# An attention and feed-forward kernel: stores of the new rows, late loads and a new order on every engine

## The chip, the cores and the metric

The kernel runs on one core of a Trainium2 chip. The time is device microseconds of one execution, the median of three runs; the profile is of one further execution. The engines are PE (matrix products and transposes), DVE, ACT, POOL, and SP, which only issues DMAs. Each runs its own instructions in the order written, and they wait for each other by semaphores.

## The reference, cut to what matters

There are B = 4 sequences of T = 256 tokens with D = 256 features. Queries (8 heads of 32) and keys and values (4 groups of 32) are made from x, normalised and rotated by position. The new keys and values are written into a cache of blocks of 16 tokens at places that a table of 257 blocks gives; then each token attends to the last 128 positions of its sequence, read back through the table. The result goes through an output matrix and an 8-bit quantised linear layer, and is added to x. A second layer follows: a linear map with a low-rank adapter chosen per sequence, then a shared feed-forward path with ReLU and an expert path weighted by the top two of eight gates, and again a residual.

```python
k_blocks = k_blocks.at[blk, :, off, :].set(k.transpose(0, 2, 1, 3))
v_blocks = v_blocks.at[blk, :, off, :].set(v.transpose(0, 2, 1, 3))
k_all = k_blocks[block_tables]...
scores = jnp.where(allowed[:, None, None, :, :], scores, -jnp.inf)
w_q = jnp.clip(jnp.round(weight / w_scale), QMIN, QMAX).astype(jnp.int8)
x_q = jnp.clip(jnp.round(x / x_scale), QMIN, QMAX).astype(jnp.int8)
acc = jnp.einsum('bnd,od->bno', x_q.astype(jnp.int32), w_q.astype(jnp.int32))
```

## The kernel before, in words

The tokens are cut into 8 tiles of 128 (m = 0 to 7; batch b = m // 2). Only a window of 128 old positions and the 256 new ones matter in each sequence, so the kernel builds a small table in memory, `kv_rows`: 1,024 rows of new keys and values (256 floats each, keys in the first half of a row and values in the second), and behind them 576 rows taken from the old blocks.

**Head.** SP issues the loads in this order (lines 285 to 300): constants, a table, the turned tokens of the batches, masks, adapters, the first part of `w_rest`, the quantised layer's weight `w_i`, the bias, the second part of `w_rest`, and, once the old blocks are in, the plain tokens `x_tok` (L300). POOL computes angles and fetches the old blocks (L349). PE makes keys and values (`keys_values`, L1116 to 1123) for batches 0, 1, 2, then the row products (L1135 to 1140: which table row each position belongs to), then batch 3, then queries. ACT copies each batch out of PSUM (`kv_copies`), and, after the root of the keys' variance (L552), turns the old blocks around (`old_part`, L548). SP stores them to `kv_rows` (L303), waits for `act_kv`, and stores the new rows in two halves of the tiles, keys and values together, as DVE finishes the keys (L309). DVE in the meantime makes masks from the row products (L841 to 851), normalises and rotates the keys (L854 to 885), multiplies the masks (L899) and derives the index list (L900 to 908). POOL waits for the index list and for all stores (L382 to 384), and then gathers rows of `kv_rows` for each batch in three pieces (`gather(b, c)`, L394).

**Tiles.** For each tile: `scores` on PE (waits for DVE to have folded the tile before), `fold` on ACT (L609) and DVE (L958), `maximum` (L965), `exps` on ACT (L619), `normalise` on DVE (L971, L972), `turn_probs` on PE (L1114), `turned_probs` on ACT (L627), `older` on POOL (L429: the part that belongs to the older block), `attend` on PE (L1266 to 1275; its second half waits for `older` and for POOL's `value_step`, L421), `output`, `quantise` on DVE (L979 to 985), `turn_rounded`, `int_product`, `residual` (L996, L1000, which reads `x_bias`, the tokens with the bias added by POOL, L374), `turn_x1`, `expert`, `up`, `shared`, `gate`, `gated`, `finished` (L1025). Products pass by helpers, so nearly all of PE's have line 1111 and its transposes 1114.

**Once only.** The queries of batches 0 and 1 are rotated by DVE (`query_step`), those of batches 2 and 3 by POOL (`rotate_scale_q`, L407 to 414, five instructions). The weight of the quantised layer is rounded by DVE (`int_weight`, L932 to 941: maximum, scale, inverse, two products L938, a clip L940), turned by PE and copied by ACT. POOL adds the adapted weights per batch (`adapted_weight`, L390). `outside_sequence` (L950, L952) writes masks for positions beyond the ends.

**Order.** The order in each engine, the PSUM bank of each step and PE's waits are written out by hand as a long list at the end of each engine's part: POOL L433 to 464, ACT L666 to 769, DVE L1027 to 1105, PE L1344 to 1530. All steps wait by counters; an engine stands at the first step whose input is not there, and with it everything behind it.

Of the kernel before, what the change touches and what calls it, by code (L numbers as in the profile page):

```python
# [27 lines left out]
P = 128  # L28
# [46 lines left out]
C_NORM = C_INTS + 2 * B  # L75
POOL_ADDS = (0, 1, 2, 3)
# [15 lines left out]
def build(nc, x, x_turned, k_blocks, v_blocks, w_qkv_in, w_rest_in, w_int, lora, tables, bias_in, consts, out):  # L92
    with ExitStack() as ctx:
# [142 lines left out]
        old_in, old_out, new_out = sem("old_in"), sem("old_out"), sem("new_out")  # L236
# [18 lines left out]
        act_exp, dve_probs, pe_pT = sem("act_exp"), sem("dve_probs"), sem("pe_pT")  # L255
        act_pT, pool_pT, pool_vd = sem("act_pT"), sem("pool_pT"), sem("pool_vd")
# [26 lines left out]
        def _(sp):  # L283
# [12 lines left out]
            sp.dma_start(bias_bc[:, :], dram_view(bias_in, [[0, P], [1, D]])).then_inc(row_in, 16)  # L296

            sp.dma_start(w_rest[:, :, W_O:], rest[:, :, W_O:]).then_inc(wrest_in[1], 16)
            sp.wait_ge(old_in, 32)
            sp.dma_start(x_tok[:, :, :], x.rearrange("b (u p) d -> p (b u) d", p=P)).then_inc(x_in, 16)  # L300

            sp.wait_ge(act_old, 2)
            sp.dma_start(kv_rows[NEW:, :].rearrange("(s o) c -> s o c", o=BLOCK), old_rows).then_inc(old_out, 16)  # L303
            sp.wait_ge(act_kv, 2 * B)
            rows = kv_rows[0:NEW, :].rearrange("(p n) c -> p n c", n=NT)
            for k in range(2):
                sp.wait_ge(dve_k, k + 1)
                tiles = slice(NT // 2 * k, NT // 2 * (k + 1))
                sp.dma_start(rows[:, tiles, :], kv_new[:, tiles, :]).then_inc(new_out, 16)  # L309
# [13 lines left out]
        def _(pool):  # L323
# [24 lines left out]
            for dst, cache in ((old_k, k_blocks), (old_v, v_blocks)):  # L348
                pool.indirect_dma_start(out=dst, out_offset=None, in_=cache.rearrange("n g o d -> n (g o d)"),  # L349
                                        in_offset=bass.IndirectOffsetOnAxis(ap=idx_h[0:B * HB, 0:1], axis=0)  # L350
                                        ).then_inc(old_in, 16)
# [31 lines left out]
            pool.wait_ge(new_out, 16 * 2)  # L383
# [39 lines left out]

            def older(m):
# [39 lines left out]
            adapted_weight(3)  # L464
# [3 lines left out]
        def _(act):  # L468
# [77 lines left out]
            def old_part(k, old):  # L546

                nc.scalar.copy(old_rows[:, :, k * P:(k + 1) * P].rearrange("s o (g d) -> s o g d", g=G),  # L548
                               old.rearrange("s (g o d) -> s o g d", g=G, o=BLOCK)).then_inc(act_old, 1)
# [122 lines left out]
            q_copies(3)  # L672
            adapted_gates()
            adapter_part(0, score_pair[1])
            root_q()
            queries(0, bA)
            first_keys(bB)
            last_keys(bB)
            adapter_part(1, turn_pair)
# [3 lines left out]
            adapter_part(2, spare_pair)  # L683
            keys(1, bT0)
            fold(1, 0)
            fold(1, 1)
            queries(1, bB)
            exps(0, 0, H // 2)
            exps(0, H // 2, H)
            fold(2, 0)  # L690
            fold(2, 1)
            exps(1, 0, H // 2)
# [904 lines left out]
```

## Time and profile before

| | |
|---|---|
| median of 3 runs | 129.36 us (129.12 to 129.6) |
| profiled execution, its own time | 129.06 us |
| its span | 127.3 us |
| PE busy | 106.6 us (84%), 735 products |
| DVE busy | 102.4 us (80%) |
| ACT busy | 85.5 us (67%) |
| POOL busy | 64.3 us (50%) |
| DMA | 9.95 MB, mean 78 GB/s |
| chain that ended last | PE 44%, DVE 29%, DMA 12%, ACT 8% |

Busy shares are of the whole span. A weight load of PE (PEld) overlaps its products. A granted clock of 1.00 is 2.4 GHz and 0.50 is 1.2 GHz.

### The profile page before, as it was taken

The numbers are of one execution on the slowest core, as the hardware profiler recorded it, in microseconds if no ns is written. First come the engines' busy times: TensorE is split into PE (matmuls) and PEld (weight loads), VectorE is DVE, ScalarE is ACT, GpSimd is POOL, SyncE is SP. The second block draws the span as 40 slices with busy tenths as digits, with TensorE's granted clock in tenths as the row PEclk, the third lists the DMA queues.
The fourth block names the chain that finished last, engine by engine and source line by source line (L and its number), as shares of the span: only waits on it lengthen the run. The fifth ranks groups of instructions, "written<-read, shape, count | busy, mean of one in ns | idle before, by whom it ended". The sixth has DMA issues, their size and how long they took to land.

```text
span 127.3 us, 2323 instructions
## 1 busy us (share of the span) xinstructions
PE 106.6 (84%) x735; PEld 74.7 (59%) x735; DVE 102.4 (80%) x230; ACT 85.5 (67%) x271; POOL 64.3 (50%) x69
## 2 busy tenths in 40 slices
PE   6989999992969943159895985999998999999990
PEld 2378988461435431057554464776677687688880
DVE  0896699999967999995979999898969878647652
ACT  2747619996155999808998994979897594434330
POOL 8795970000577899805891799930620360550000
PEclk9999999999689999855999999999999999999999
DMA  3999997554042301000210000000000200200022
GB/s 98 299 364 253 184 295 255 136 199 184 1 117 88 115 9 31 10 5 0 68 58 0 0 5 0 3 0 5 0 0 3 88 0 0 82 0 8 0 82 82
DMA packets 6412, 9.95 MB, mean 78 GB/s; under 512 B 752, under 2 KB 5140, under 8 KB 6292
## 3 DMA queue, kind: packets, MB, share of 16 engines
q1 hardware_dynamic: 5008, 6.99, 17.6%
q0 software_dynamic: 704, 2.16, 6.4%
q10 hardware_dynamic: 688, 0.66, 1.6%
q8 instruction: 6, 0.10, 0.3%
q14 instruction: 6, 0.05, 0.1%
HBM read 7.12 MB, written 2.69 MB: 77 GB/s over the span
## 4 chain that ended last, share of the span: by engine, by line
PE 44%; DVE 29%; DMA 12%; ACT 8%; issue 3%; POOL 1%; SPq 1%; DVEq 0%; POOLq 0%
PE ps_spare L1111 15%; PE ps_turn L1111 12%; PE ps_scores L1111 9%; PE ps_turn L1114 7%; DMA kv_rows<-kv_new 5%; DVE probs L972 5%; DMA xT<-in_x_turned 4%; ACT probs L619 4%; DVE w_i L938 3%; DMA kv<-kv_rows,idx 2%; DVE folded L958 2%; DVE neg_max L965 2%; DVE xT L1000 1%; ACT folded L609 1%; PE ps_spare L1114 1%
## 5 line engine op out<-in xcount | busy, mean ns | idle before, releaser
L619 ACT ACTIVATE probs<-folded,neg_max 128x128 f32<-128x128 f32 x64 | 24.8, 394 | 0.0
L429 POOL TENSOR_SCALAR_AFFINE_SELECT turned<-turned 128x1024 f32<-128x1024 f32 x8 | 8.7, 1094 | 27.7 <-ACT turned L627 27.7
L394 POOL DMA_INDIRECT kv<-kv_rows,idx x12 | 12.1, 1007 | 17.6 <-DMA kv_rows<-kv_new 14.7
L1114 PE MATMUL ps_turn<-cst,probs 128*128 128x128 f32 x64 | 9.6, 299 | 4.6 <-DVE probs L972 4.6
L627 ACT COPY turned<-ps_turn 128x1024 f32<-128x1024 f32 x8 | 8.1, 1012 | 7.6 <-PE ps_turn L1114 7.4
L958 DVE COPY_PREDICATED folded<-cst,ps_scores 128x512 f32<-128x512 uint32 x16 | 11.0, 727 | 2.6 <-ACT folded L609 2.5
L972 DVE TENSOR_TENSOR probs<-probs,rden 128x1024 f32<-128x1024 f32 x8 | 12.5, 1557 | 0.3
L619 ACT ACTIVATION_READ_ACCUMULATOR probs<-folded,neg_max 128x1 f32 x64 | 12.3, 193 | 0.0
L1114 PEld LDWEIGHTS ps_turn<-cst,probs 128*128 128x128 f32 x64 | 7.9, 155 | 7.3 <-issue 6.1
L1111 PE MATMUL ps_scores<-w_qkv,xT 128*128 128x256 f32 x48 | 11.0, 382 | 0.4 <-DMA xT<-in_x_turned 0.4
L1111 PEld LDWEIGHTS ps_scores<-w_qkv,xT 128*128 128x128 f32 x48 | 9.0, 190 | 2.0 <-issue 0.9
L965 DVE TENSOR_REDUCE neg_max<-folded 128x8 f32<-128x1024 f32 x8 | 9.7, 1209 | 0.1
L609 ACT COPY folded<-ps_scores 128x512 f32<-128x512 f32 x16 | 8.9, 586 | 1.2 <-PE ps_scores L1111 1.1
L390 POOL TENSOR_TENSOR w_comp<-w_comp,w_proj 128x1024 f32<-128x1024 f32 x4 | 9.6, 2403 | 0.0
L1111 PE MATMUL ps_scores<-kT,qT 32*128 32x256 f32 x128 | 9.2, 406 | 0.0
L1111 PEld LDWEIGHTS ps_spare<-k_raw,w_comp 128*128 128x128 f32 x56 | 7.2, 191 | 0.7 <-issue 0.4
L1111 PE MATMUL ps_spare<-k_raw,w_comp 128*128 128x128 f32 x56 | 7.5, 277 | 0.0
L1111 PEld LDWEIGHTS ps_scores<-kT,qT 32*128 32x128 f32 x128 | 6.8, 201 | 0.6
L1111 PE MATMUL ps_spare<-ones 128*128 128x512 bf16 x15 | 5.5, 548 | 1.0 <-POOL ones L332 1.0
L1111 PE MATMUL ps_spare<-w_comp,k_raw 128*128 128x264 f32 x20 | 5.4, 392 | 0.2 <-ACT yT L641 0.2
L1111 PE MATMUL ps_spare<-w_rest,kv_new 128*128 128x256 f32 x16 | 4.2, 386 | 1.4 <-DVE xT L1000 1.4
L1111 PE MATMUL ps_scores<-b_proj,a_sel 128*128 128x512 f32 x8 | 5.2, 786 | 0.0
(237 smaller groups left out, 272.4 us busy)
## 6 DMA issues: line engine op xcount, KB each, us to landing
xT<-in_x_turned SPq DMA_DIRECT2D x4, 256.0 KB, 5.6
x_tok<-in_x SPq DMA_DIRECT2D x1, 1024.0 KB, 5.5
kv_rows<-kv_new SPq DMA_DIRECT2D x2, 512.0 KB, 6.3
w_rest<-in_w_rest SPq DMA_DIRECT2D x1, 904.0 KB, 11.9
out_x<-xT SPq DMA_DIRECT2D x3, 256.0 KB, 2.1
kv_rows<-turned SPq DMA_DIRECT2D x1, 576.0 KB
w_qkv<-in_w_qkv ACTq DMA_DIRECT2D x2, 256.0 KB, 4.2
w_rest<-in_w_rest SPq DMA_DIRECT2D x1, 512.0 KB, 12.0
```

What stands on the lines that cost most here:

```text
L390: pool.tensor_tensor(w_comp[:, b, :, 0:X_GATE], w_comp[:, b, :, 0:X_GATE], w_proj[:, :, 0:X_GATE], ALU.add).then_inc(pool_eff, 1)
L394: pool.indirect_dma_start(out=kv[:, b, c, :], out_offset=None, in_=kv_rows[:, :], in_offset=bass.IndirectOffsetOnAxis(ap=idx[:, c, b:b + 1 ...
L429: pool.affine_select(pT_old[:, m % 2, :, :], pT_all[:, m % 2, :, :], pattern=[[0, H], [-1, P]], compare_op=ALU.is_gt, fill=0.0, base=0, ch ...
L609: nc.scalar.copy(folded[:, n % 2, 4 * k:4 * k + 4, :], ps_scores[:, 2 * k:2 * k + 2, :].rearrange("p g (i k) -> p (g i) k", i=GS)[:, :, P: ...
L619: nc.scalar.activation(probs[:, n % 2, h, :], folded[:, n % 2, h, :], ACT.Exp, bias=neg_max[:, n % 2, h:h + 1], accum_out=den[:, n % 2, h: ...
L627: nc.scalar.copy(pT_all[:, m % 2, :, :].rearrange("p h t -> p (h t)"), ps_turn[:, :, :].rearrange("p k t -> p (k t)")).then_inc(act_pT, 1)
L938: last = dve.tensor_scalar(w_i[:, c, :], w_i[:, c, :], w_inv[:, c:c + 1], MAGIC, ALU.mult, ALU.add)
L958: dve.copy_predicated(folded[:, n % 2, 4 * k:4 * k + 4, :], cst[:, C_OLD:C_OLD + P].bitcast(U32).unsqueeze(1).to_broadcast([P, H // 2, P]) ...
L965: dve.tensor_reduce(neg_max[:, n % 2, :], folded[:, n % 2, :, :], AX.X, ALU.max, negate=True).then_inc(dve_max, 1)
L972: dve.tensor_tensor(probs[:, q, :, :], probs[:, q, :, :], rden[:, q, :].unsqueeze(2).to_broadcast([P, H, P]), ALU.mult).then_inc(dve_probs, 1)
L1111: return nc.tensor.matmul(out_, lhsT, rhs, start=start, stop=stop)
L1114: return nc.tensor.transpose(out_, in_, ident)
```

## The change

New keys and values are stored apart: first the value halves of all rows, as soon as ACT has copied them, then the key halves in two parts. The old blocks are turned ahead of the root, each as soon as its own fetch is in, and their store is issued by ACT. The second part of `w_rest`, the bias and the tokens are loaded behind the new rows' stores and after the third gather of batch 0 has landed; POOL's `bias` waits for them. The row products stand ahead of batch 2's keys and values. DVE multiplies the masks before the keys, and drops the clip of the rounded weight. A routine by which POOL could normalise some tiles is added, with an empty set of tiles. The exponentials no longer wait for the normalisation two tiles before, only for its turning. POOL's, ACT's, DVE's and PE's lists have a new order and new banks.

```diff
+POOL_NORM = ()
@@ SP
-            sp.dma_start(bias_bc[:, :], dram_view(bias_in, [[0, P], [1, D]])).then_inc(row_in, 16)
-            sp.dma_start(w_rest[:, :, W_O:], rest[:, :, W_O:]).then_inc(wrest_in[1], 16)
-            sp.wait_ge(old_in, 32)
-            sp.dma_start(x_tok[:, :, :], x.rearrange("b (u p) d -> p (b u) d", p=P)).then_inc(x_in, 16)
-            sp.wait_ge(act_old, 2)
-            sp.dma_start(kv_rows[NEW:, :].rearrange("(s o) c -> s o c", o=BLOCK), old_rows).then_inc(old_out, 16)
+            rows = kv_rows[0:NEW, :].rearrange("(p n) c -> p n c", n=NT)
             sp.wait_ge(act_kv, 2 * B)
-            rows = kv_rows[0:NEW, :].rearrange("(p n) c -> p n c", n=NT)
+            sp.dma_start(rows[:, :, P:], kv_new[:, :, P:]).then_inc(new_out, 16)
             for k in range(2):
                 sp.wait_ge(dve_k, k + 1)
                 tiles = slice(NT // 2 * k, NT // 2 * (k + 1))
-                sp.dma_start(rows[:, tiles, :], kv_new[:, tiles, :]).then_inc(new_out, 16)
+                sp.dma_start(rows[:, tiles, 0:P], kv_new[:, tiles, 0:P]).then_inc(new_out, 16)
+            sp.wait_ge(kv_end[0], 16)
+            sp.dma_start(w_rest[:, :, W_O:], rest[:, :, W_O:]).then_inc(wrest_in[1], 16)
+            sp.dma_start(bias_bc[:, :], dram_view(bias_in, [[0, P], [1, D]])).then_inc(row_in, 16)
+            sp.dma_start(x_tok[:, :, :], x.rearrange("b (u p) d -> p (b u) d", p=P)).then_inc(x_in, 16)
@@ POOL, bias and the wait ahead of the gathers
+                pool.wait_ge(row_in, 16)
+                pool.wait_ge(x_in, 16)
...
-            pool.wait_ge(new_out, 16 * 2)
+            pool.wait_ge(new_out, 16 * 3)
@@ POOL, order
             gather(2, 1)
+            bias(0)
+            value_step(0)
+            gather(2, 2)
             rotate_scale_q(2)
-            gather(2, 2)
-            value_step(0)
-            adapted_weight(0)
-            value_step(1)
             older(0)
+            rotate_scale_q(3)
+            older(1)
             gather(3, 0)
-            value_step(2)
             gather(3, 1)
             gather(3, 2)
-            older(1)
-            bias(0)
+            value_step(1)
+            adapted_weight(0)
             older(2)
-            rotate_scale_q(3)
             adapted_weight(1)
+            adapted_weight(2)
+            value_step(2)
+            older(3)
+            value_step(3)
+            older(4)
+            adapted_weight(3)
             bias(1)
-            older(3)
-            older(4)
-            value_step(3)
             older(5)
             older(6)
-            adapted_weight(2)
             older(7)
-            adapted_weight(3)
@@ ACT
+            old_part(0, old_k)
+            old_part(1, old_v)
+            act.wait_ge(act_old, 2)
+            act.dma_start(kv_rows[NEW:, :].rearrange("(s o) c -> s o c", o=BLOCK), old_rows).then_inc(old_out, 16)
             act.wait_ge(dve_var, 1)
             nc.scalar.activation(std[:, 0:NT * G], var[:, 0:NT * G], ACT.Sqrt).then_inc(act_std, 1)
-            act.wait_ge(old_in, 32)
-            old_part(0, old_k)
-            old_part(1, old_v)
...
                     act.wait_ge(pe_pT, n - 1)
-                    act.wait_ge(dve_probs, n - 1)
@@ DVE
+            link(dve.tensor_tensor(m_ge[:, :, :], m_ge[:, :, :], m_le[:, :, :], ALU.mult))
             def variance(sq, tiles, seg):
...
-            link(dve.tensor_tensor(m_ge[:, :, :], m_ge[:, :, :], m_le[:, :, :], ALU.mult))
...
-                link(last)
-                dve.tensor_scalar(w_i[:, :, :], w_i[:, :, :], MAGIC + QMAX, MAGIC - QMAX - 1,
-                                  ALU.min, ALU.max).then_inc(dve_wround, 1)
+                last.then_inc(dve_wround, 1)
@@ DVE, order up to the fourth maximum
             variance_rest()
             outside_sequence(0)
-            query_step(1)
+            outside_sequence(1)
+            int_weight()
             fold(0, 0)
             fold(0, 1)
-            outside_sequence(1)
             maximum(0)
+            query_step(1)
             fold(1, 0)
             fold(1, 1)
+            normalise(0)
             maximum(1)
-            int_weight()
-            normalise(0)
             fold(2, 0)
             fold(2, 1)
+            maximum(2)
+            outside_sequence(2)
             normalise(1)
-            maximum(2)
+            quantise(0, bA)
             fold(3, 0)
+            outside_sequence(3)
             fold(3, 1)
-            outside_sequence(2)
             maximum(3)
@@ PE
             keys_values(0)
             keys_values(1)
-            keys_values(2)
             pe.wait_ge(masks_in, 16)
             pe.wait_ge(dve_rows, 3)
...
             last.then_inc(pe_rows, 1)
+            keys_values(2)
             keys_values(3)
```

PE's list after the change, its steps up to attend(2) (waits and banks left out):

```
projected_weight, projected_adapters, adapter(0), queries(0), first_keys, adapted_gates, last_keys,
scores(0), adapter(1), scores(1), adapter(2), keys(1), queries(1), adapter(3), scores(2), turn_probs(0),
keys(2), queries(2), attend(0), scores(3), output(0), turn_probs(1), turn_rounded(0), queries(3),
int_weight, attend(1), scores(4), int_product(0), output(1), turn_probs(2), keys(3), turn_x1(0),
turn_rounded(1), scores(5), attend(2)
```

## Rows read from the trace of the kernel before

**Rows 1.** Stretch, length, busy PE, PEld, DVE, ACT, POOL; clock, DMA share, GB/s
```profile
28.80:39.70 10.90, 7.15 (x23) 3.76 (x25) 9.37 (x24) 4.65 (x15) 5.29 (x5) 0.84 0.28 97
39.70:73.30 33.60, 23.75 (x216) 14.91 (x215) 29.93 (x43) 28.46 (x92) 23.54 (x23) 0.90 0.11 32
73.30:124.20 50.90, 48.35 (x387) 36.94 (x383) 40.13 (x107) 33.51 (x123) 20.15 (x13) 1.00 0.05 17
```

**Rows 2.** The chain that ended last: start us, us, what
```profile
7.00 5.42 PE ps_scores L1111 x24
12.41 1.25 PE ps_turn L1111 x12
...
25.26 6.99 DMA kv_rows<-kv_new
...
34.61 2.78 DMA kv<-kv_rows,idx
...
39.77 1.25 PE ps_scores L1111 x20
```

**Rows 3.** Timeline from 19 to 29 us: start us, us, engine, line, operation
```profile
19.42 1.88 ACT L548 COPY turned<-folded 36x2048 f32<-36x2048 f32 x1
...
25.16 0.57 DVE L899 TENSOR_TENSOR m_ge<-m_ge,m_le 128x816 bf16<-128x816 bf16 x1
...
28.74 0.17 DVE L908 COPY_PREDICATED idx<-unwritten,fall_i 128x4 int32<-128x4 uint32 x1
```

**Rows 4.** DMA issues: count, KB each, median us from issue to landing
```profile
x_tok<-in_x SPq DMA_DIRECT2D x1, 1024.0 KB, 5.5
kv_rows<-kv_new SPq DMA_DIRECT2D x2, 512.0 KB, 6.3
...
out_x<-xT SPq DMA_DIRECT2D x3, 256.0 KB, 2.1
...
w_rest<-in_w_rest SPq DMA_DIRECT2D x1, 512.0 KB, 12.0
...
kv<-kv_rows,idx POOLq DMA_INDIRECT x12, 3.0
```

**Rows 5.** Timeline of POOL from 33 to 48 us (eight gathers, then a rotation)
```profile
33.03 1.27 POOL L394 DMA_INDIRECT kv<-kv_rows,idx  x1 [14.66 <-DMA kv_rows<-kv_new]
...
42.43 0.95 POOL L394 DMA_INDIRECT kv<-kv_rows,idx  x1 [0.30 <-issue]
43.39 1.49 POOL L407 TENSOR_TENSOR rot_b<-q_raw,sin_q 128x256 f32<-128x256 f32 x2
...
47.56 1.05 POOL L414 TENSOR_TENSOR q_sq<-rot_a,rstd 128x512 f32<-128x512 f32 x1
```

**Rows 6.** POOL's groups: names, shapes, count | busy us, mean ns | idle before
```profile
L390 POOL TENSOR_TENSOR w_comp<-w_comp,w_proj 128x1024 f32<-128x1024 f32 x4 | 9.6, 2403 | 0.0
L429 POOL TENSOR_SCALAR_AFFINE_SELECT turned<-turned 128x1024 f32<-128x1024 f32 x8 | 8.7, 1094 | 27.7 <-ACT turned L627 27.7
L374 POOL TENSOR_TENSOR x_tok<-x_tok,bias_bc 128x1024 f32<-128x1024 f32 x2 | 4.7, 2360 | 0.0
...
L421 POOL TENSOR_TENSOR v_diff<-kv 128x256 f32<-128x256 f32 x4 | 3.0, 758 | 0.0
```

**Rows 7.** Single lines: ns min/median/max, first and last start us, form
```profile
L411 POOL TENSOR_TENSOR rot_a<-rot_a,rot_b x2: 1270/1702/2134, 46.2 to 74.7; 128x512 f32<-128x512 f32 x2
...
L938 DVE TENSOR_SCALAR w_i<-w_i,w_inv x2: 873/1992/3111, 49.1 to 49.9; 128x256 f32<-128x256 f32 x2
...
L972 DVE TENSOR_TENSOR probs<-probs,rden x8: 1225/1226/2751, 54.0 to 105.5; 128x1024 f32<-128x1024 f32 x8
...
L958 DVE COPY_PREDICATED folded<-cst,ps_scores x16: 709/726/747, 41.7 to 99.4; 128x512 f32<-128x512 uint32 x16
```

**Rows 8.** Timeline of PE at the end of attend(2)
```profile
72.75 0.61 PE L1111 MATMUL ps_turn<-turned,v_diff 128*32 128x256 f32 x8
```

**Rows 9.** Busy times summed over four short stretches between 73.3 and 81.8 us
```profile
sum 2.84, PE 2.84 PEld 1.78 DVE 2.81 ACT 2.82 POOL 2.76; mean PE 0.71 PEld 0.44 DVE 0.70 ACT 0.71 POOL 0.69
```

More of the change, by code:

```diff
@@ L1255, in turn_probs @@
             def turn_probs(m):
-                pe.wait_ge(dve_probs, m + 1)
+                if m in POOL_NORM:
+                    pe.wait_ge(pool_probs, POOL_NORM.index(m) + 1)
+                else:
+                    pe.wait_ge(dve_probs, m + 1 - sum(k < m for k in POOL_NORM))
                 for h in range(H):
@@ L1378, in _ @@
+            output(0, bA)
+            pe.wait_ge(act_qT, 3)
             turn_probs(1)
-            pe.wait_ge(act_qT, 3)
-            attend(0, bA)
             pe.wait_ge(act_pT, 2)
-            output(0, bT1)
+            turn_rounded(0, bT0)
+            queries(3, bT1)
             pe.wait_ge(act_kT, 4)
-            pe.wait_ge(act_oT, 1)
+            pe.wait_ge(dve_yround, 1)
             int_weight()
+            pe.wait_ge(act_yT, 1)
+            attend(1, bT0)
             scores(4)
-            turn_rounded(0, bT0)
@@ L1398, in _ @@
+            pe.wait_ge(dve_yround, 2)
+            turn_x1(0, bA)
             pe.wait_ge(act_pT, 3)
+            turn_rounded(1, bT0)
+            scores(5)
             attend(2, bT1)
-            turn_rounded(1, bT0)
-            pe.wait_ge(act_eff, 4)
-            scores(5)
-            pe.wait_ge(dve_x1, 1)
-            int_product(1, bA)
-            pe.wait_ge(dve_yround, 2)
-            turn_x1(0, bB)
+            pe.wait_ge(act_x1T, 1)
+            expert(0, bA)
             pe.wait_ge(act_oT, 3)
+            output(2, bT1)
@@ L1416, in _ @@
-            queries(3, bT1)
+            turn_probs(4)
+            pe.wait_ge(dve_out, 1)
+            turn_rounded(2, bB)
             pe.wait_ge(act_x1T, 2)
-            turn_rounded(2, bB)
-            pe.wait_ge(dve_yround, 3)
-            keys(3, bA)
+            attend(3, bA)
+            pe.wait_ge(act_pT, 5)
+            expert(1, bT0)
             pe.wait_ge(act_yT, 3)
-            expert(1, bB)
-            pe.wait_ge(act_kT, 5)
-            up(0, bA)
-            pe.wait_ge(dve_moe, 1)
@@ L1437, in _ @@
+            turn_rounded(3, bT1)
+            pe.wait_ge(act_oT, 5)
+            turn_x1(2, bA)
+            pe.wait_ge(act_u, 2)
+            output(4, bB)
+            pe.wait_ge(act_yT, 4)
+            pe.wait_ge(dve_moe, 2)
             turn_probs(5)
-            pe.wait_ge(act_oT, 4)
-            output(3, bA)
-            pe.wait_ge(dve_moe, 2)
-            attend(4, bB)
+            pe.wait_ge(act_x1T, 3)
+            int_product(3, bA)
+            pe.wait_ge(dve_yround, 5)
+            shared(1, bB)
@@ L1458, in _ @@
-            turn_x1(3, bT0)
+            turn_rounded(4, bT0)
+            turn_x1(3, bT1)
+            pe.wait_ge(dve_x1, 4)
+            up(2, bA)
+            pe.wait_ge(dve_out, 2)
+            attend(5, bB)
             pe.wait_ge(act_u, 3)
@@ L1463, in _ @@
             turn_probs(6)
-            pe.wait_ge(dve_out, 2)
+            pe.wait_ge(act_oT, 6)
             expert(2, bB)
+            pe.wait_ge(act_pT, 7)
+            output(5, bT1)
+            up(3, bT0)
             pe.wait_ge(dve_x1, 5)
-            turn_x1(4, bA)
-            pe.wait_ge(act_pT, 7)
-            attend(5, bT1)
-            shared(2, bT0)
-            pe.wait_ge(act_oT, 6)
-            output(5, bT1)
+            attend(6, bA)
+            pe.wait_ge(dve_yround, 6)
+            turn_rounded(5, bT1)
@@ L1485, in _ @@
             turn_probs(7)
[L1486 to L1491 removed]
+            pe.wait_ge(dve_yround, 7)
+            expert(3, bA)
+            pe.wait_ge(dve_x1, 6)
+            shared(2, bB)
+            pe.wait_ge(act_pT, 8)
+            shared(3, bT1)
+            pe.wait_ge(dve_out, 3)
+            turn_rounded(6, bB)
+            attend(7, bT0)
```

373 lines of the change are left out of this document (181 added, 192 removed).

## The prediction, made before the changed kernel ran

> **What bounds the kernel now.** I read the busy table by stretches first, then the chain of work that ended last, then the DMA issues, then POOL. By stretches [rows 1] the kernel has two halves. From 73.3 us on, PE is busy 48.35 of 50.9 us at full clock: that half is PE's work and nothing else. Before it PE idles: 3.75 us of 28.8 to 39.7 and 9.85 us of 39.7 to 73.3, at granted clocks of 0.84 and 0.90. DVE is busy 29.9 of 33.6 us there, so it is the nearest rival of any wait. The chain [rows 2] says how that first part begins: PE's 24 products of the first three batches, twelve row products that end at 13.66, DVE's work to 25.26, then 6.99 us in which everything waits for the new rows to land in memory, then the gathers, and the first scores at 39.77. ScalarE turns the old blocks from 19.42 on, in two copies of 1.88 [rows 3]; their store is queued ahead of both stores of new rows, so three writes drain together behind that late start.
>
> **What the change does to the head.** The row products move ahead of the third batch: 24 products take 5.42 us [rows 2], so a batch is 1.81, and DVE starts its part 1.8 us earlier. The mask product (0.57 us, [rows 3]) only changes place, from behind the keys to ahead of them: nothing in the sum, but the keys gain 1.2 and not 1.8. ScalarE has its batch copies done at that time anyway. The index list, which ended at 28.91 [rows 3], ends at 27.1.
>
> The old blocks are turned before ScalarE waits for the variance, so 19.42 becomes about 16.5 (both landings are past by then) and their store starts near 20.4 instead of 23.1, on ScalarE's own queue. The root behind it on ScalarE comes at 20.7, later than before; DVE asks for it at 21.7, so it costs nothing. The value halves (512 KB) are stored from 16.5 on. What is left behind the keys is 512 KB in two issues, the last at about 24.05. No row shows a store in pieces of 512 B. From below it lands like the 256 KB output stores, 2.1 us after issue, at 26.2; from above like the last store of new rows, 7.0 us, at 31.1 [rows 2, 4]. Nothing else is in flight, so I take the value near the lower end, 3 us: 27.1, together with the index list. The first gather follows the last of the two by 0.77 (32.26 to 33.03, [rows 2, 5]): 27.9, which is **5.1 us earlier**.
>
> What that starts is the next question. SP now waits for the third gather's landing before it loads the late half of the weights, the bias and the tokens. Eight gathers start 9.40 us apart from first to last [rows 5], 1.34 each; the third starts at 30.6, and with 3.0 us to land [rows 4] SP goes on at 33.6. The three loads are 512 + 128 + 1024 KB; the token load of 1024 KB alone took 5.5 us, so in proportion 8.9 [rows 4]: **42.5**. Lower end 5.5 (39.1), upper end the 12.0 of the 512 KB load that stood in a full queue plus 5.5, 17.5 (51.1).
>
> **The new pace: POOL's order.** The bias addition of the first half stands in POOL's new order right behind the eighth gather (37.3), and now waits for the tokens. Queued behind it are a value difference, gather(2,2), the rotation of queries 2, older(0), the rotation of queries 3, older(1), the three gathers of batch 3, value_step(1), adapted_weight(0), older(2). For each of older(0), (1), (2) PE's attend waits. By their rows, value_step 0.8, older 1.1, bias 2.4, adapted 2.4 [rows 6], a rotation 5.2 (43.39 to 48.61, [rows 5]) and the second one 0.9 more, as one instruction of it took 2.13 instead of 1.27 beside DVE [rows 7]: 2.4 + 0.8 + 1.3 + 5.2 + 1.1 + 6.1 + 1.1 + 4.0 + 0.8 + 2.4 + 1.1 = 26.2, from 42.5 to 68.7. The last products of attend(2) take 0.6 more [rows 8]: **69.3**, where they ended at 73.3 (72.75 and the next start, [rows 8]).
>
> DVE and ScalarE must keep up with that. The weight quantisation took 5.8 us from 48.07 to 53.87, most of it in one product of 3.11 us that stood beside POOL's addition, where its twin took 0.87 [rows 7]. Ahead of the first fold POOL only issues gathers, so I take 0.87 twice, and the final clip is gone: about 3 us. With the first scores at 35.5 (4.2 earlier) DVE can fold from 38. From there to the third normalisation it has 8 copies (5.8, [rows 7]), four maxima and three reciprocals (5.4), three products of 1.23 (3.7, [rows 7]), one query step (4.0), one quantisation of y (1.3) and two masks (1.4): 21.6, and with some 3 us of waits for ScalarE it is at 63. Turning and copying take about 2.6 more, 65.6, which lies within the 66.6 at which POOL wants the third block. So POOL's order decides, by 1 us only. What is late next, should POOL be quicker, is DVE.
>
> The rest costs or brings nothing: the set of tiles normalised by POOL is empty, so that new routine never runs; ScalarE's dropped wait for the normalisation is covered by its wait for the turned block, which comes later; the adapters and gates in other places are the same PE work under the same waits.
>
> **The sum.** At attend(2) the kernel is 4.0 us ahead. In the new order PE has by then also done turn_rounded(1), scores(5), turn_x1(0), queries(3), keys(3), which before lay behind it: 2.84 us [rows 9]. The rest is PE at full clock in both, with the 2.55 us of idle [rows 1] kept, and the last 3.1 us after PE's end kept. 4.0 + 2.8 = **6.8 us**. The profiled execution took 129.06 us with a span of 127.3; that gives 122.3, and on the median of 129.36 it gives 122.6.
>
> **A rule against it.** The weight products and POOL's additions show it: 0.87 against 3.11, and a normalisation of 1.23 took 2.75 while the bias was added [rows 7]. The Trainium skill, page "SBUF — State Buffer", section "SBUF: two separate sides", states that VectorE and GpSimd share a pair of ports under an exclusive lock for a whole instruction, and that a two-input VectorE operation counts when GpSimd reads SBUF as well. The rows agree for DVE's side; whether POOL's are drawn out as much hangs on who starts first.
>
> **Rivals.**
> 1. *The port is fought over on POOL's side too* (0.12). Between the tokens and older(2) POOL has 14 two-input instructions, and DVE now has its query step in the same stretch. If every second is drawn out by the 0.86 seen once [rows 7], that is 6.0, of which 0.9 is counted: the gain falls to 1.7, 127.7 us. Against it: of the ten instructions of the two rotations before, only that one was much drawn out, though DVE was busy beside both. The lock of the page named above would give this time if DVE mostly started first.
> 2. *POOL is not the pace* (0.10). The loads land at 39.1. Then DVE's 65.6 decides, attend(2) ends near 66.7 and the gain is 9.4, 120.0; should the PE idle of the last half go as well, 117.5.
> 3. *The stores land as late as they did* (0.08): 512 B pieces cost as much as full rows, 7.0 us, gathers at 31.9. Everything behind moves by 4.0: 126.6.
> 4. *Slower: the tokens come too late* (0.09). One mechanism: they stand last of three loads which now collide with the gathers of batches 1 and 2, and nine POOL items stand behind them. From a landing of 49.3 on, the gain of 6.8 is gone. At the upper end of 51.1 the loss is 1.8: 131.2. For it: a 512 KB load took 12.0. Against it: that one was issued with more than 1 MB of other loads still in flight.
> 5. *No change* (0.04): the lead is given back in the last half, where DVE is busy 40.1 of 50.9 us [rows 1] and the new order makes PE wait more: 129.4.
>
> **The numbers.** The forecast has 0.57; its own range is 120.0 to 125.0. Rivals 1, 2 and 3 are faster too: 0.57 + 0.12 + 0.10 + 0.08 = 0.87 for faster by over 0.5% (about what a measurement of this kernel can tell), 0.04 for within it, 0.09 for slower. The range reaches from the lower end of rival 2, 117.5, to 128.5, just past rival 1: it leaves out rivals 4 and 5 (0.13) and some tails.
>
> **What would show it.** Row products end near 11.9; index list near 27.1; first gather near 27.9; tokens landed near 42.5 with POOL idle from 37.3 until then; attend(2) ending near 69; the stretch behind it on PE as full as before; the two weight products under 1 us each. I would be wrong in the main step if POOL had no long wait ahead of its first bias addition, or if PE's waits between 45 and 69 were mostly for DVE's normalisation.

## The result, and the profile after

The changed kernel takes **132.96 us** (median of four runs, 132.65 to 133.38) beside 129.24 us (129.0 to 129.6) for the kernel before on the same chip: a ratio of 1.029, with a 95% interval of 1.025 to 1.033. It is slower by 3.7 us, where 6.8 us less were forecast, and it lies outside the range of 117.5 to 128.5. A few runs of some kernels were slow, over 1.5% above the fastest of the same kernel: medians and ranges below are over all runs, and a ratio with its 95% interval compares the fast ones.

The page of the profiled execution, 133.38 us with a span of 131.6 (129.06 and 127.3 before), which is the slowest of the four. The first lines are busy times, the last is the granted clock by slices of 3.3 us.

```profile
PE 109.6 (83%) x735; PEld 76.8 (58%) x735; DVE 100.5 (76%) x229; ACT 85.3 (65%) x271; POOL 67.6 (51%) x69
...
PEclk9999999999959999658999998569999999999999
```

DVE has less to do than before and ACT as much. PE has the same 735 products and is busy 3.0 us longer, at a mean granted clock of 0.935 (0.960 before). So the lost time is to be looked for in waits and in the clock, not in work.

The engines' busy times by stretches, as in [rows 1], cut where this kernel's own phases end: the first scores at 36.06, the end of attend(2) at 75.0, and two short stretches behind it.

```profile
28.80:36.06 7.26, 4.58 (x26) 3.07 (x26) 6.99 (x18) 4.64 (x14) 5.17 (x5) 1.00 0.22 70
36.06:75.00 38.94, 29.02 (x250) 17.57 (x249) 27.77 (x50) 30.10 (x98) 29.26 (x26) 0.87 0.23 72
75.00:81.30 6.30, 3.16 (x26) 2.65 (x22) 6.30 (x5) 3.30 (x15) 5.41 (x3) 0.97 0.01 1
81.30:86.00 4.70, 4.70 (x31) 3.93 (x32) 3.88 (x12) 1.90 (x9) 0.00 (x0) 0.50 0.00 0
86.00:129.02 43.02, 41.18 (x304) 31.04 (x303) 31.80 (x88) 26.25 (x96) 11.27 (x8) 0.98 0.07 23
```

The first scores are 3.7 us earlier than before (39.77, [rows 2]). From there to attend(2) the kernel before took 33.6 us, and this one 38.9: at 75.0 the lead is gone and 1.7 us more. Behind it come 6.3 us in which PE works for half of the time, and 4.7 us at a clock of 0.50. Both have to be explained: how the lead was lost, and what happened behind it.

POOL from the first gather to the third older part shows the first. The columns are start, us, line, operation, count, and in brackets the idle time ahead and what ended it.

```profile
29.67 1.39 POOL L397 DMA_INDIRECT kv<-kv_rows,idx  x1 [9.44 <-DMA kv_rows<-kv_new]
...
38.88 0.95 POOL L397 DMA_INDIRECT kv<-kv_rows,idx  x1 [0.30 <-issue]
45.86 2.36 POOL L377 TENSOR_TENSOR x_tok<-x_tok,bias_bc 128x1024 f32<-128x1024 f32 x1 [6.04 <-DMA x_tok<-in_x]
48.17 1.73 POOL L424 TENSOR_TENSOR v_diff<-kv 128x256 f32<-128x256 f32 x1
50.05 0.97 POOL L397 DMA_INDIRECT kv<-kv_rows,idx  x1 [0.15 <-issue]
51.04 1.42 POOL L410 TENSOR_TENSOR rot_b<-q_raw,sin_q 128x256 f32<-128x256 f32 x2
...
55.19 1.91 POOL L417 TENSOR_TENSOR q_sq<-rot_a,rstd 128x512 f32<-128x512 f32 x1
57.06 1.09 POOL L439 TENSOR_SCALAR_AFFINE_SELECT turned<-turned 128x1024 f32<-128x1024 f32 x1
...
64.72 1.20 POOL L439 TENSOR_SCALAR_AFFINE_SELECT turned<-turned 128x1024 f32<-128x1024 f32 x1 [1.45 <-ACT turned L638]
...
73.00 1.08 POOL L439 TENSOR_SCALAR_AFFINE_SELECT turned<-turned 128x1024 f32<-128x1024 f32 x1
74.06 4.68 POOL L393 TENSOR_TENSOR w_comp<-w_comp,w_proj 128x1024 f32<-128x1024 f32 x2
```

The first gather is 3.4 us earlier than before (33.03, [rows 5]). Then POOL stands 6.04 us at the bias addition until the tokens are in, and everything behind it in its list stands as well: the ninth gather, two query rotations, three older parts. The last line names the second matter, two additions in a row at 74.06, just when DVE starts the product of normalise(3):

```profile
54.91 1.28 DVE L985 TENSOR_TENSOR probs<-probs,rden 128x1024 f32<-128x1024 f32 x1
62.64 0.43 DVE L992 TENSOR_REDUCE y_scale<-ps_spare 128x1 f32<-128x256 f32 x1 [6.45 <-PE ps_spare L1124]
...
74.07 5.76 DVE L985 TENSOR_TENSOR probs<-probs,rden 128x1024 f32<-128x1024 f32 x1
...
84.19 1.22 DVE L985 TENSOR_TENSOR probs<-probs,rden 128x1024 f32<-128x1024 f32 x1
```

These are lines of DVE's timeline. Undisturbed the product takes 1.22 or 1.23 us. At 74.07 it took 5.76: 4.53 us more, which is POOL's pair of additions (74.06 to 78.74) to within 0.15, with its own work behind them. The second line is DVE idle for 6.45 us for PE's output(0), which stands behind attend(0): by 56 us DVE was ahead of POOL, and not the other way round.

PE's timeline joins the two. Each bracket is a wait of PE.

```profile
53.24 0.52 PE L1127 MATMUL ps_spare<-cst,kv 128*128 128x128 f32 x3 [2.73 <-DMA kv<-kv_rows,idx]
57.25 1.09 PE L1127 MATMUL ps_turn<-cst,q_sq 128*128 128x128 f32 x4 [3.49 <-POOL q_sq L417]
...
74.47 0.61 PE L1124 MATMUL ps_turn<-turned,v_diff 128*32 128x256 f32 x8
...
81.29 0.62 PE L1124 MATMUL ps_scores<-penalty,ones 1*128 1x512 bf16 x4 [3.14 <-DVE folded L967]
81.67 1.94 PE L1124 MATMUL ps_scores<-kT,qT 32*128 32x256 f32 x16
```

It waits 2.73 us for the rows of the gather that stood behind the bias, 3.49 us for the rotation that stood behind it too, and 3.14 us for the fold that stood behind DVE's long product. The last line took 1.94 us; the same products took 1.05 at 73.03. That is the halved clock.

### The profile page after: what moved, and what is told of

Read it like the earlier page. It is cut to its first block, busy times and chain, and to the rows that moved or that the text cites. A ratio compares the mean times of both kernels' runs of the same rounds, so it can differ in the third digit from the quotient of the medians.

```text
span 131.6 us, 2322 instructions
## 1 busy us (share of the span) xinstructions
PE 109.6 (83%) x735; PEld 76.8 (58%) x735; DVE 100.5 (76%) x229; ACT 85.3 (65%) x271; POOL 67.6 (51%) x69
## 4 chain that ended last, share of the span: by engine, by line
PE 35%; DVE 25%; DMA 17%; POOL 10%; ACT 6%; issue 5%; SPq 1%; POOLq 0%
PE ps_spare L1124 12%; PE ps_turn L1124 9%; PE ps_scores L1124 7%; DMA x_tok<-in_x 7%; DVE probs L985 5%; PE ps_turn L1127 5%; DMA xT<-in_x_turned 4%; ACT probs L630 3%; DMA kv_rows<-kv_new 3%; DVE folded L967 3%; DVE neg_max L974 3%; POOL kv L397 3%; DMA kv<-kv_rows,idx 2%; POOL x_tok L377 2%; ACT turned L638 2%
## 5 line engine op out<-in xcount | busy, mean ns | idle before, releaser
L985 DVE TENSOR_TENSOR probs<-probs,rden 128x1024 f32<-128x1024 f32 x8 | 14.9, 1866 | 0.3
L1124 PE MATMUL ps_scores<-kT,qT 32*128 32x256 f32 x128 | 9.9, 431 | 0.0
L377 POOL TENSOR_TENSOR x_tok<-x_tok,bias_bc 128x1024 f32<-128x1024 f32 x2 | 4.9, 2450 | 6.0 <-DMA x_tok<-in_x 6.0
L992 DVE TENSOR_REDUCE y_scale<-ps_spare 128x1 f32<-128x256 f32 x5 | 2.1, 421 | 7.3 <-PE ps_spare L1124 7.2
L1124 PE MATMUL ps_spare<-w_rest,rot_a 128*128 128x256 f32 x24 | 7.2, 427 | 0.3 <-DVE kv_new L998 0.3
L1124 PE MATMUL ps_turn<-b_proj,a_sel 128*128 128x512 f32 x12 | 6.9, 705 | 0.0
L674 ACT ACTIVATE top_e<-top 128x2 f32<-128x2 f32 x8 | 2.4, 294 | 6.8 <-DVE top L1019 6.8
```

Of the source, the lines that this page charges most:

```text
L985: dve.tensor_tensor(probs[:, q, :, :], probs[:, q, :, :], rden[:, q, :].unsqueeze(2).to_broadcast([P, H, P]), ALU.mult).then_inc(dve_probs, 1)
L1124: return nc.tensor.matmul(out_, lhsT, rhs, start=start, stop=stop)
```

## The experiments

The change has two halves which can be told apart: the **head** (stores, late loads, row products, mask product, dropped clip, and the wait that the exponentials lost) and the **lists** (the new order on POOL, ACT, DVE and PE). In the diffs, line numbers are left out, as they move by a few between kernels.

### Either half alone

```diff
@@ e1_head_only: the changed kernel, with the four lists of the kernel before
-            gather(2, 1)
-            bias(0)
-            value_step(0)
...
+            gather(2, 1)
+            rotate_scale_q(2)
+            gather(2, 2)
@@ e2_order_only: the kernel before, with the four new lists
-            gather(2, 1)
-            rotate_scale_q(2)
...
+            gather(2, 1)
+            bias(0)
+            value_step(0)
```

> The changed stores, loads and row products with the four old lists. POOL's first bias addition then stands far behind the gathers, so late tokens hold nobody. Theory (late tokens plus POOL's additions in the new list cost the time, the head itself gains): first gather near 29.7 instead of 33.0, and most of the 3.4 us come through: 126 to 127 us. Rival (the head itself is what loses, by stores and loads that collide): 129.5 us or more. Rival (the order lost all of it): also 126 to 127, told apart by the other runs.

> The four new lists on the old stores and loads. The tokens are in before 25 us, so the first bias addition waits for nothing, but it and all behind it start after the old gathers end, near 43.4 instead of 45.9. Theory: about 2 us faster than the changed kernel, 130 to 131.5 us, with the long normalisation beside POOL's additions still there. Rival (the new order is bad by itself, wherever the tokens are): 133 us or more, since the gathers start 3.4 us later.

The head alone: **126.92 us** (126.79 to 128.09), ratio 0.981 (0.973 to 0.988). The lists alone: **130.28 us** (129.32 to 132.01), ratio 1.005 (1.000 to 1.009). The kernel before took 129.2 beside them. So the head gains 2.3 us (2.5 by the ratio), the lists cost 1.1 (0.6 by the ratio), and together they cost 3.7: 4.9 us more than the two alone add up to, 5.6 by the ratios. That surplus is what an explanation has to hit.

In the lists alone the tokens are loaded early, so that POOL's bias follows its gathers without a wait, but the gathers are as late as before:

```profile
43.01 0.95 POOL L394 DMA_INDIRECT kv<-kv_rows,idx  x1 [0.30 <-issue]
43.98 2.36 POOL L374 TENSOR_TENSOR x_tok<-x_tok,bias_bc 128x1024 f32<-128x1024 f32 x1
...
72.06 1.08 POOL L429 TENSOR_SCALAR_AFFINE_SELECT turned<-turned 128x1024 f32<-128x1024 f32 x1
73.12 4.67 POOL L390 TENSOR_TENSOR w_comp<-w_comp,w_proj 128x1024 f32<-128x1024 f32 x2
```

It had its eighth gather 4.1 us later than the changed kernel and yet the third older part 0.9 us earlier. The pair of additions follows here too, and the product of normalise(3) took 5.75 us. So the pair is a cost of the lists, and no part of the surplus.

### The late loads, and the bias that waits for them

Two ways to take the wait away: move the addition, or move the loads.

```diff
@@ e3_bias_later: the changed kernel, POOL's list
             gather(2, 1)
-            bias(0)
             value_step(0)
...
             older(1)
+            bias(0)
             gather(3, 0)
@@ e7_loads_early: the changed kernel, SP
+            sp.dma_start(bias_bc[:, :], ...).then_inc(row_in, 16)
+            sp.dma_start(w_rest[:, :, W_O:], ...).then_inc(wrest_in[1], 16)
+            sp.wait_ge(old_in[0], 16)
+            sp.wait_ge(old_in[1], 16)
+            sp.dma_start(x_tok[:, :, :], ...).then_inc(x_in, 16)
             sp.wait_ge(act_kv, 2 * B)
             sp.dma_start(rows[:, :, P:], kv_new[:, :, P:]).then_inc(new_out, 16)
...
-            sp.wait_ge(kv_end[0], 16)
-            sp.dma_start(w_rest[:, :, W_O:], ...)
-            sp.dma_start(bias_bc[:, :], ...)
-            sp.dma_start(x_tok[:, :, :], ...)
```

> The changed kernel with one step of POOL moved: the first bias addition behind the second older part instead of behind the eighth gather. Theory: POOL goes on near 40 instead of 48.2, third older part 5 to 8 us earlier, time 125 to 128 us. Rival (DVE and ScalarE set the pace up to there, POOL's wait is mostly cover): not more than 2 us faster, 131 us or more.

> The changed kernel with the second part of the weights, the bias and the tokens loaded in the head again, ahead of the stores; POOL's order as changed. The first bias addition then starts near 40 instead of 45.9, if the gathers start as early as now. Theory (late tokens): 5 to 6 us less to the third older part, but stores again behind 1.6 MB, gathers about 1.5 us later: 127 to 130 us. Rival (late tokens are mostly cover): 132 us or more.

With the bias later: **127.08 us** (126.91 to 129.7), ratio 0.981 (0.972 to 0.990), 5.9 us below the changed kernel. With the loads early: **128.15 us** (127.37 to 128.83), ratio 0.991 (0.987 to 0.995), 4.8 us below it. The second number answers the surplus: with the loads back in the head, the rest of the head and the lists together gain 1.0 us (129.11 beside it; 1.2 by the ratio), where the parts add up to 2.3 - 1.1 = 1.2 (1.9 by the ratios). What is left of the surplus is 0.2 to 0.7 us, so the two halves collide at this point above all.

The profile of the kernel with early loads agrees: no wait at the bias, the third older part at 68.45 (forecast 68.7, for a case in which the tokens came at 42.5; here the bias starts at 40.59 and the rotation then waits 2.08 us for DVE).

```profile
40.59 2.36 POOL L378 TENSOR_TENSOR x_tok<-x_tok,bias_bc 128x1024 f32<-128x1024 f32 x1
...
46.90 1.43 POOL L411 TENSOR_TENSOR rot_b<-q_raw,sin_q 128x256 f32<-128x256 f32 x2 [2.08 <-DVE q_sq L898]
...
68.45 1.08 POOL L440 TENSOR_SCALAR_AFFINE_SELECT turned<-turned 128x1024 f32<-128x1024 f32 x1
```

The early loads cost the stores something in turn: the last store landed in 4.6 us (3.9 with late loads) and the first gather stood at 30.13, 0.5 us later. By these profiles that is all that the late loads save.

A third way, the same three loads in another order:

```diff
@@ e12_tokens_first: the changed kernel, SP
             sp.wait_ge(kv_end[0], 16)
-            sp.dma_start(w_rest[:, :, W_O:], ...).then_inc(wrest_in[1], 16)
             sp.dma_start(bias_bc[:, :], ...).then_inc(row_in, 16)
             sp.dma_start(x_tok[:, :, :], ...).then_inc(x_in, 16)
+            sp.dma_start(w_rest[:, :, W_O:], ...).then_inc(wrest_in[1], 16)
```

> The changed kernel with the late loads in another order: bias and tokens ahead of the second part of the weights. The tokens land some 2 to 3 us earlier, near 43; the weights are needed at 61 only. Theory (POOL's order starts with the tokens' landing and sets the pace to the third attention): the time falls by about as much, 130 to 131.3 us. Rival (other waits take over at once): 132.3 us or more.

**131.87 us** (130.67 to 132.13), ratio 1.016 (1.009 to 1.023), 1.1 us below the changed kernel by the medians and some 1.6 by the ratios: between what the two theories said, so it decides little. POOL waited 4.63 us, not 6.04, but its third older part came at 73.09 (73.00 before), as the second one now waited 2.38 us for ScalarE. Half a MB less ahead of the tokens was worth 1.4 us of the wait, and 4.63 us of it stayed. In the profiles the gain lies behind attend(2), and it is the clock's: PE waited as long for the fold, but went on at full clock before the clock fell too.

```profile
81.37 0.40 PE L1124 MATMUL ps_scores<-penalty,ones 1*128 1x512 bf16 x4 [3.15 <-DVE folded L967]
81.59 1.60 PE L1124 MATMUL ps_scores<-kT,qT 32*128 32x256 f32 x16
...
86.21 1.07 PE L1127 MATMUL ps_turn<-cst,probs 128*128 128x128 f32 x8
```

From the end of that wait to the end of the last of these PE needed 5.9 us here, and 7.4 us for the same products in the changed kernel (81.29 to 88.66). Nothing in these profiles ties that to the edit, so the earlier tokens are not shown to have gained anything.

### POOL's two additions in a row

```diff
@@ e8_adds_later: the changed kernel, POOL's list
             older(2)
-            adapted_weight(1)
-            adapted_weight(2)
             value_step(2)
             older(3)
+            adapted_weight(1)
             value_step(3)
             older(4)
-            adapted_weight(3)
             bias(1)
             older(5)
+            adapted_weight(2)
             older(6)
             older(7)
+            adapted_weight(3)
@@ e4_bias_adds_later: this and the edit of e3_bias_later
```

> As the run with the bias later, and the adapted-weight additions of batches 1, 2 and 3 moved behind the fourth, sixth and eighth older part, so that no two of them stand together beside a normalisation. Theory (one normalisation of 5.76 us and the halved clock behind it cost some 4 to 6 us): another 3 us or more off, 121 to 125 us. Rival (the long normalisation had slack behind it): within 1 us of the run with the bias later.

> The changed kernel with only the three adapted-weight additions moved. Theory (the normalisation of 5.76 us stood on the path here, since PE then waited 3.14 us for the fold behind it and its clock halved): 3 to 5 us faster than the changed kernel, 128 to 130 us. Rival (slack behind it, as with the bias later): 132 us or more.

In the changed kernel alone: **129.92 us** (129.45 to 132.02), ratio 1.007 (1.004 to 1.010), 3.0 us faster than the changed kernel. Its third older part stands at 72.79 (73.00), so all of that lies behind attend(2). The product of normalise(3) took 1.81 us, and PE went on without a wait and at full clock:

```profile
76.88 1.06 PE L1124 MATMUL ps_turn<-k_raw,w_comp 128*128 128x128 f32 x8
77.87 0.40 PE L1124 MATMUL ps_scores<-penalty,ones 1*128 1x512 bf16 x4
78.09 1.03 PE L1124 MATMUL ps_scores<-kT,qT 32*128 32x256 f32 x16
```

On top of the later bias the same edit brought nothing: **127.16 us** (126.96 to 129.31), ratio 0.981 (0.974 to 0.989), against 127.08. With the bias later the product of normalise(3) was even longer, 8.50 us where the bias alone was moved and 3.87 with the additions moved too (in an execution of 129.31 us), and yet that made no difference to the time. PE had another wait in front in both kernels, of 3.98 and 3.99 us for the rows of batch 3, and of DVE's long product only a wait of 1.37 us for the fold reached it. From the timelines of the kernel in which the bias alone was moved, PE, then DVE, then POOL:

```profile
67.90 0.52 PE L1127 MATMUL ps_spare<-cst,kv 128*128 128x128 f32 x3 [3.98 <-DMA kv<-kv_rows,idx]
```

```profile
67.08 8.50 DVE L985 TENSOR_TENSOR probs<-probs,rden 128x1024 f32<-128x1024 f32 x1
```

```profile
61.40 1.79 POOL L397 DMA_INDIRECT kv<-kv_rows,idx  x1 [0.16 <-issue]
...
66.40 2.34 POOL L393 TENSOR_TENSOR w_comp<-w_comp,w_proj 128x1024 f32<-128x1024 f32 x1
68.70 1.09 POOL L439 TENSOR_SCALAR_AFFINE_SELECT turned<-turned 128x1024 f32<-128x1024 f32 x1
69.76 4.66 POOL L393 TENSOR_TENSOR w_comp<-w_comp,w_proj 128x1024 f32<-128x1024 f32 x2
```

### The gathers of batch 3 ahead of the rotations

The wait of 3.98 us says what is late next: gathers that stand at 61.4 in POOL's list, though their indices have been there since 28.

```diff
@@ e5_gathers_early: e3_bias_later, and in POOL's list
             gather(2, 1)
+            gather(2, 2)
+            gather(3, 0)
+            gather(3, 1)
+            gather(3, 2)
             value_step(0)
-            gather(2, 2)
             rotate_scale_q(2)
...
             bias(0)
-            gather(3, 0)
-            gather(3, 1)
-            gather(3, 2)
@@ e6_gathers_adds: this, and the additions as in e4_bias_adds_later
@@ e11_one_add_later: e5_gathers_early, with adapted_weight(2) alone behind older(3)
@@ e9_head_gathers: e1_head_only, with the gathers moved in the same way
```

> The changed kernel with the bias later and, besides, the last four gathers (the third of batch 2, all of batch 3) right behind the first eight. In the run with the bias later PE waited 3.98 us for the rows of batch 3 and its clock halved behind that. Theory (what a POOL instruction holds up is the cost, one after another): that wait goes, 122 to 125 us. Rival (the long normalisation beside POOL's additions then takes the whole gain): 126.5 us or more.

> As the run before with the adapted-weight additions of batches 1 to 3 apart and later. With the wait for the rows gone, the normalisation beside the additions has no slack behind it any more. Theory (the additions held DVE, but PE was waiting for rows at that time anyway): now at least 1.5 us faster than the run with only the gathers early, 120.5 to 123.5 us. Rival (the additions never mattered): within 0.7 us of it.

> The same version with only the third adapted-weight addition moved behind the fourth older part, so that it and the second no longer stand together. Theory (an addition costs what it draws out at its place, and moving it only moves the block): within 1 us of the version, 123 to 125 us. Rival (two in a row are the harm): 1 us or more faster, under 122.8 us.

> The new head with the four old lists, and the last four gathers right behind the first eight. With the old lists PE waited 4.2 us for the rows of batch 2. Theory (waits for rows behind other POOL work are on the path): 2 to 4 us less than the head alone, 123 to 125 us. Rival (in the old order DVE is the pace there, 0.3 us idle between the products' waits): 126.3 us or more.

The first: **123.83 us** (122.32 to 124.91), ratio 0.961 (0.955 to 0.968), 5.3 us faster than the kernel before (129.11 beside it; 5.0 by the ratio) and 9.1 faster than the change as it was made. Its busy times, in the fastest of its four runs (122.32 us), before and behind the end of attend(2), columns as above:

```profile
40.00:68.97 28.97, 22.62 (x222) 14.22 (x214) 26.75 (x44) 27.11 (x92) 27.57 (x22) 1.00 0.20 67
68.97:117.90 48.93, 46.25 (x352) 35.07 (x352) 39.17 (x103) 31.54 (x118) 16.54 (x11) 1.00 0.06 20
```

attend(2) ends at 69.0, and PE then is busy 46.3 of 48.9 us at a clock of 1.00. This is the picture that the forecast had drawn, with 69.3 for that point and 48.1 us behind it.

None of the other three is clearly better. With all additions later it is 125.06 us (124.07 to 125.91), ratio 0.966 (0.961 to 0.971), with one of them later 124.33 (123.48 to 124.71), ratio 0.959 (0.953 to 0.964): at least 1.5 us had been expected from the first of these, and it did not come. An addition that is moved meets another product of DVE: with all of them moved normalise(3) took 1.23 us but normalise(6) took 2.77, and PE waited 0.90 us for POOL and 1.80 us for DVE. Not all of the difference is the edit's: of the 3.6 us between the two profiled spans (120.6 and 124.2) 2.35 are there by the third older part (66.22 and 68.57), ahead of the first addition that was moved. The head alone with early gathers is 127.06 (125.64 to 127.97), ratio 0.984 (0.977 to 0.991), against 126.92 and 0.981 without. There PE's wait for the rows of batch 2 goes (4.23 us in the head alone), and another takes its place, 2.51 us at 54.16 for a normalisation that took 3.14 us beside POOL's addition. So the early gathers are shown to pay with the new lists only.

### Value halves ahead of the keys

```diff
@@ e10_whole_rows: e5_gathers_early, SP
-            sp.dma_start(rows[:, :, P:], kv_new[:, :, P:]).then_inc(new_out, 16)
...
-                sp.dma_start(rows[:, tiles, 0:P], kv_new[:, tiles, 0:P]).then_inc(new_out, 16)
+                sp.dma_start(rows[:, tiles, :], kv_new[:, tiles, :]).then_inc(new_out, 16)
@@ POOL
-            pool.wait_ge(new_out, 16 * 3)
+            pool.wait_ge(new_out, 16 * 2)
```

> The version with the bias later and the gathers early, but each new row stored whole behind its keys instead of the value halves ahead. Theory (the early value store is what the stores gain): 1 MB behind the keys takes 5 to 6 us to land instead of 3.9, first gather near 31 instead of 29.3, 1 to 2 us slower, 125 to 126 us. Rival (only the old blocks' earlier store mattered, 4 KB pieces are as quick): within 0.7 us.

**124.18 us** (123.43 to 125.11), ratio 0.962 (0.954 to 0.969): 0.35 us above its parent, which is less than the two intervals leave open. The last store of whole rows landed in 5.01 us, and the first gather stood at 30.30, 1.0 us later than with the halves (29.28). So what the halves save is 1 us of the gather's start and less than that of the time. Of the 3.1 us between the landing before (6.99) and after (3.90), whole rows are 1.1 by this run and the loads beside them 0.7 by the run with early loads (4.62). The other 1.3 go by difference to the old blocks' earlier store on a queue of its own, which no run takes alone.

## Why the prediction was wrong

The profiled execution was to take 122.3 us and took 133.38. Of these 11.1 us, 5.7 lie ahead of the end of attend(2) (75.0 where 69.3 was forecast) and 5.9 behind it; 0.5 comes back after PE's end, where the span has 2.6 us left instead of 3.1.

**The head: right in its mechanism, 1.8 us too good.** Row products were to end near 11.9 and ended at 12.66; 0.6 of that is the later landing of the turned tokens in this execution. The index list ended at 28.04 (forecast 27.1), mostly for the same reason. The last store was issued at 25.0 (forecast 24.05) and landed in 3.90 us where I took 3. Together the first gather came at 29.67 instead of 27.9: 3.4 us earlier than before, not 5.1. The two weight products took 0.66 us together (forecast 1.74, 3.98 before by [rows 7]), as they stood beside gathers only. That the head gains is shown by itself: 2.3 us.

**The tokens: 45.7 instead of 42.5.** SP went on 2.1 us later than forecast (35.71 against 33.6), 1.8 of it the head's. The loads then took 10.0 us where 8.9 had been scaled from [rows 4]; the landings of after, by issue:

```profile
x_tok<-in_x SPq DMA_DIRECT2D x1, 1024.0 KB, 9.1
...
kv_rows<-kv_new SPq DMA_DIRECT2D x1, 512.0 KB, 3.5
kv_rows<-kv_new SPq DMA_DIRECT2D x2, 256.0 KB, 3.7
w_rest<-in_w_rest SPq DMA_DIRECT2D x1, 512.0 KB, 4.4
```

The value lay inside the bounds given (39.1 to 51.1).

**POOL's list: 28.4 us instead of 26.2.** That is from the tokens (45.7) to the end of the third older part (73.00 + 1.08). 1.45 us of it is a wait for ScalarE that the sum had not; a value step of 1.73 and a query product of 1.91 were drawn out by some 0.9 each, against 0.9 that the sum allowed in all. Older(2) ended at 74.08, 5.4 us later than the 68.7 forecast: 3.2 from the tokens, 2.2 from here. That POOL's order decides was right: each of the two long waits of PE before 60 us was for something behind the bias. That DVE would be the next by 1 us was not: it stood idle for 6.45 us.

**The step that failed** is the sentence "The rest is PE at full clock in both, with the 2.55 us of idle kept". Behind attend(2) PE needed 54.0 us (75.0 to 129.0) where 48.1 were forecast (50.9 - 2.8). The windows give it: idle 3.14 + 1.84 = 4.98, which is 2.4 more than 2.55; 4.70 us at a clock of 0.50, which at 1.00 would be 2.35; and 41.2 us at 0.98, some 0.8. Together 5.6 of 5.9. The pair of additions is behind most of it: with the two moved, attend(2) stayed where it was, PE stood for neither the fold nor the clock, and it needed 50.3 us for the same stretch (3.7 less; 3.0 by the medians):

```profile
74.90:86.00 11.10, 10.52 (x92) 7.54 (x92) 10.77 (x23) 10.27 (x39) 4.73 (x4) 1.00 0.01 2
86.00:125.20 39.20, 35.45 (x260) 27.34 (x260) 28.61 (x82) 21.04 (x81) 11.18 (x7) 1.00 0.07 25
```

Of the 2.2 us that remain over 48.1, 1.8 are idle time, 4.33 us here in place of 2.55. The share of the clock is not fixed: in the kernel with the tokens first the same wait cost 1.5 us less of it. I had the rows for it, 3.11 us of a product beside one addition and 2.75 of a normalisation beside the bias [rows 7]; I asked only where POOL's own instructions would be drawn out, and let adapted_weight(1) and (2), which the diff puts side by side behind older(2), go without a price, as they lay behind the point at which my sum stopped.

**The rule against it.** The 5.76 us product is what is to be seen of DVE kept out for two whole additions. The Trainium skill, page "SBUF — State Buffer", section "SBUF: two separate sides", says that VectorE and GpSimd share a pair of ports under an exclusive lock, which whoever starts first holds for a whole instruction while the other is blocked; a VectorE operation with two SBUF inputs counts when GpSimd reads SBUF. The trace agrees, and goes further: the 4.53 us of waiting here are two instructions of POOL in a row (4.68), and the 7.27 us in the kernel with the bias later (67.08 to 74.35) span the rest of an addition, an older part of one input, and the pair. I drew rival 1 from that rule, and looked for its price on POOL's side. It came on DVE's: of POOL's 14 two-input instructions two were drawn out, by 0.9 us each, not seven.

**The rivals.** Rival 4 is the mechanism that ran, tokens late and nine items behind them, and both ways of taking it away show it (5.9 and 4.8 us). Its condition was mis-sized: I had it decide from a landing of 49.3, and the loss came at 45.7. The break-even was worked out from the whole gain of 6.8, and behind the landing that was too large by 2.2 us of POOL's list and 5.9 us behind attend(2). With the stretches that were measured there, and one us of landing taken as one us of time, the estimate is 45.7 less the 4.3 us between the two profiled executions: 41.4. So the landing that I forecast myself, 42.5, would not have been early enough. The kernel with early loads, whose bias starts at 40.59, bears that out: its profiled execution took 128.83 us beside 129.06 before. A chance of 0.09 for the other side came from the same sum. Rival 5 (0.04) named the second loss, a lead given back in the last half by waits of PE, though it stopped at no change. Rival 1 has the fight over the port, on the other engine. Rival 3 fell (3.9 us, not 7.0), and rival 2 asked for loads at 39.1.

**What stays open:** why PE's idle time behind attend(2) is 1.8 us above that of before even with the additions moved; and what decides whether DVE's product gets in between two instructions of POOL or stands for all of them.

## What to carry to other kernels

When a load is moved late to clear the way for another, go down the list of the engine that waits for it and price everything queued behind the waiting instruction; here a move of one line (the addition behind the older part) turned 3.7 us lost into 2.1 us gained, and four gathers moved forward, whose inputs had long been there, gave 3.3 more (2.5 by the ratios). Price each moved instruction at its new neighbours on the other engine, past the point at which the sum seems decided: two POOL additions side by side cost 3.0 us in the changed kernel, and nothing to be seen once PE had a longer wait in front of them. And test the halves of a change apart and together: a surplus over their sum says that they act on each other, and its size is what the point where they meet has to account for.

## What the runs showed of the hardware that had not been expected

- A two-input product of DVE of 1.23 us stood for the whole of what POOL had in a row: 5.75 to 5.77 us in four kernels beside two additions, 8.50 us where an addition, an older part and two additions followed each other. In the kernel with early gathers, where the product started at 67.95 and the pair at 67.28, it took 2.79 and the pair 5.68 instead of 4.68: so it seems to have come in between the two. The one of 8.50 us had started as far into an addition (67.08 and 66.40) and did not.
- After PE's wait of 3.14 us the granted clock was 0.50 (1.2 GHz) for 4.7 us, and 16 score products took 1.94 us instead of 1.05. It fell later after waits as long: with the tokens first (3.15 us) the same products took 1.60, with the lists alone (3.05 us) 1.14.
- A store of 512 KB in pieces of 512 B landed in 3.5 us, two of 256 KB each in 3.7 (median); the same rows stored whole, in pieces of 4 KB and two stores of 512 KB, in 4.4 (median). For 512 KB the small pieces were no slower here.
- The load of 1024 KB took 9.1 us behind two others and beside gathers, 8.2 us with one of them moved behind it, 6.3 us in the head of the kernel with early loads, 5.5 before. The gathers beside it paid too: the latest landed 7.0 us after its issue, where before none took more than 3.1.
